# Attention: two row maxima in every step, weighted sums in column halves, another place for the output's transposes

## What was changed

In every one of the 8 steps PE now computes two maxima, one before and one after the scores; before, steps 0 to 6 had two and the last pair came after step 7. The weighted sum of a key tile, except that of the first tile of a group, is computed in two halves of 256 queries, and the halves are put in consecutive places: for the tiles 1 and 2 into two steps, for the last tile around the second maximum of the next group's step 0. The output's transposes move from behind the first weighted sum in step 2 to between the scores and the second maximum, and DVE's output step moves from after maximum 5 to after maximum 4. The ring of probability tiles grows from 4 to 8. Some register loads in the sparse layers name bounds.

```diff
@@ sparse layers
-                        before = sp.value_load(table[0:1, bass.ds(e + (2 * P - (RE - 1)), 1)])
+                        before = sp.value_load(table[0:1, bass.ds(e + (2 * P - (RE - 1)), 1)], min_val=0, max_val=n_tiles)
...
@@ attention
-    LEAD, QR = 2, 4
+    LEAD, QR, PR = 2, 4, 8
...
-        prob = [sb(f"prob{i}", [P, 2, N]) for i in range(QR)]
+        prob = [sb(f"prob{i}", [P, 2, N]) for i in range(PR)]
...
-                def weigh(G, k, tt):
-
-                    if tt == 0 and not (known(G) and G == 0):
-                        pe.wait_ge(oT_ready, G)
+                def weigh(G, k, tt, part, parts):
+
                     if tt == 0:
+                        if not (known(G) and G == 0):
+                            pe.wait_ge(oT_ready, G)
                         pe.wait_ge(val_ready, G + 1)
-                    pe.wait_ge(p_ready, G * STEPS + (2 * tt + 2))
+                    if part == 0:
+                        pe.wait_ge(p_ready, G * STEPS + (2 * tt + 2))
+                    cols = slice(part * (N // parts), (part + 1) * (N // parts))
                     for head in range(GQ):
-                        last = nc.tensor.matmul(o_bank[head * VW:(head + 1) * VW, :], val[k % RING][:, tt, :],
-                                                prob[(2 * tt + head // 2) % QR][:, head % 2, :], start=(tt == 0), stop=(tt == NT - 1))
-                    last.then_inc(pv_done, 1)
+                        last = nc.tensor.matmul(o_bank[head * VW:(head + 1) * VW, cols], val[k % RING][:, tt, :],
+                                                prob[2 * tt + head // 2][:, head % 2, cols], start=(tt == 0),
+                                                stop=(tt == NT - 1 and part == parts - 1))
+                    if part == parts - 1:
+                        last.then_inc(pv_done, 1)
...
                     for n in range(STEPS):
-                        if ahead and n < STEPS - 1:
+                        if ahead:
                             maximum(G + LEAD, (k + LEAD) % QR, 2 * n)
                         if n == 4 and not final:
                             transpose_maxima(G + 1, (k + 1) % QR)
...
+                        if n == 0 and not first:
+
+                            weigh(G - 1, (k - 1) % QR, NT - 1, 0, 2)
+                        if n == 2 and not first:
+                            transpose_output(G - 1, (k - 1) % QR)
+                        if ahead:
                             maximum(G + LEAD, (k + LEAD) % QR, 2 * n + 1)
-
-                        if n == 0 and not (known(G) and G == 0):
-                            weigh(G - 1, (k - 1) % QR, NT - 1)
-                        if n and n % 2 == 0:
-                            weigh(G, k, n // 2 - 1)
-                        if n == 2 and not (known(G) and G == 0):
-                            transpose_output(G - 1, (k - 1) % QR)
-                    if ahead:
-                        maximum(G + LEAD, (k + LEAD) % QR, MAXES - 2)
-                        maximum(G + LEAD, (k + LEAD) % QR, MAXES - 1)
+                        if n == 0 and not first:
+                            weigh(G - 1, (k - 1) % QR, NT - 1, 1, 2)
+                        if n == 2:
+                            weigh(G, k, 0, 0, 1)
+                        if n >= 4:
+                            weigh(G, k, n // 2 - 1, n % 2, 2)
...
-                        act.wait_ge(pv_done, G * NT + (n // 2 - 1))
-                    nc.scalar.activation(prob[n % QR][:, :, :], s_bank[n % RING][:, :, :], ACT.Exp).then_inc(p_ready, 1)
+                        act.wait_ge(pv_done, G * NT + (n // 2 - 3))
+                    nc.scalar.activation(prob[n][:, :, :], s_bank[n % RING][:, :, :], ACT.Exp).then_inc(p_ready, 1)
...
-                        if n == 5 and not (known(G) and G == 0):
+                        if n == 4 and not (known(G) and G == 0):
                             output(G - 1, (k - 1) % QR)
```

More of the change, by code:

```diff
@@ L1241, in _ @@
                     if j > 2 and not static:
-                        new = pool.value_load(table[0:1, 2 * P + NE + j:2 * P + NE + j + 1])
+                        new = pool.value_load(table[0:1, 2 * P + NE + j:2 * P + NE + j + 1], min_val=0, max_val=16)
                         pool.wait_ge(added[(j - 1) % 2], new + landed(j - 1))
@@ L1262, in expert @@
                         return half(j, k), k // 2 % RE
-                    e = pe.value_load(table[0:1, bass.ds(j, 1)])
-                    place = pe.value_load(table[0:1, bass.ds(j + P, 1)])
+                    e = pe.value_load(table[0:1, bass.ds(j, 1)], min_val=0, max_val=NE - 1)
+                    place = pe.value_load(table[0:1, bass.ds(j + P, 1)], min_val=0, max_val=RE - 1)
                     return e, place
@@ L1805, in body @@
                             pe.wait_ge(k_in[b], 16 * (len(K_PART) + 1))
+                    first = known(G) and G == 0
                     for n in range(STEPS):
-                        if ahead and n < STEPS - 1:
+                        if ahead:
                             maximum(G + LEAD, (k + LEAD) % QR, 2 * n)
@@ L1814, in body @@
                             scores(G + 1, (k + 1) % QR, 0)
-                        if ahead and n < STEPS - 1:
-                            maximum(G + LEAD, (k + LEAD) % QR, 2 * n + 1)
-                        if n == 0 and not (known(G) and G == 0):
-                            weigh(G - 1, (k - 1) % QR, NT - 1)
-                        if n and n % 2 == 0:
-                            weigh(G, k, n // 2 - 1)
-                        if n == 2 and not (known(G) and G == 0):
-                            transpose_output(G - 1, (k - 1) % QR)
-                    if ahead:
-                        maximum(G + LEAD, (k + LEAD) % QR, MAXES - 2)
-                        maximum(G + LEAD, (k + LEAD) % QR, MAXES - 1)
+                        if n == 0 and not first:
[3 more added lines that the diff above has]
+                        if ahead:
+                            maximum(G + LEAD, (k + LEAD) % QR, 2 * n + 1)
+                        if n == 0 and not first:
[4 more added lines that the diff above has]
+                            weigh(G, k, n // 2 - 1, n % 2, 2)
                 groups(pe, body)
-                weigh(GROUPS - 1, QR - 1, NT - 1)
+                for part in range(2):
+                    weigh(GROUPS - 1, QR - 1, NT - 1, part, 2)
                 transpose_output(GROUPS - 1, QR - 1)
@@ L1835, in exponentials @@
                     act.wait_ge(s_ps, G * STEPS + (n + 1))
-                    if not (known(G) and G * STEPS + n < QR):
-                        act.wait_ge(pv_done, G * NT + (n // 2 - 1))
-                    nc.scalar.activation(prob[n % QR][:, :, :], s_bank[n % RING][:, :, :], ACT.Exp).then_inc(p_ready, 1)
+                    if not (known(G) and G * STEPS + n < PR):
+                        act.wait_ge(pv_done, G * NT + (n // 2 - 3))
+                    nc.scalar.activation(prob[n][:, :, :], s_bank[n % RING][:, :, :], ACT.Exp).then_inc(p_ready, 1)
                 def copy_maxima(G, k):
```

## What the kernel has to compute

```python
def _L1_xattn_ref(q, k, v):
    B, S, E = q.shape
    H, KV = (NUM_Q_HEADS, NUM_KV_HEADS)          # 32, 8
    D = E // H                                   # 16
    G = H // KV                                  # 4
    qh = q.reshape(B, S, KV, G, D).transpose(0, 2, 3, 1, 4)
    kh = k.reshape(B, S, KV, D).transpose(0, 2, 1, 3)
    vh = v.reshape(B, S, KV, D).transpose(0, 2, 1, 3)
    scores = jnp.einsum('bkgsd,bktd->bkgst', qh, kh) / math.sqrt(D)
    weights = jax.nn.softmax(scores, axis=-1)
    out = jnp.einsum('bkgst,bktd->bkgsd', weights, vh)
    return out.transpose(0, 3, 1, 2, 4).reshape(B, S, E)
...
x = x + _L1_xattn_ref(_layernorm(x, axis=-1), ctx_512, ctx_512)
```

## Baseline

| | value |
|---|---|
| time, median of 3 | 2224.22 us (2222.45 to 2226.09) |
| the profiled execution | span 2219.4 us, 33593 instructions; of its own time no record is kept beside the three above |
| PE busy | 1828.5 us (82%) |
| DVE busy | 1457.5 us (66%) |
| ACT busy | 1049.0 us (47%) |
| POOL busy | 881.8 us (40%) |
| of 1350 to 1450 us, in the attention: PE, DVE, ACT busy | 89.47, 75.02, 64.16 us |
| TensorE clock granted from 1350 to 1650 us | 1.00 of full speed |

### Its profile

How to read it: one execution, slowest core, us unless ns; L and a number is a source line. 1 busy time by engine, 2 the same in 40 slices (tenths; PEclk the granted TensorE clock), 3 DMA queues, 4 the chain that set the end, 5 groups by cost and what they waited for, 6 DMA issues and landing times. The chain is left out here.

```text
span 2219.4 us, 33593 instructions
## 1 busy us (share of the span) xinstructions
PE 1828.5 (82%) x8271; PEld 893.2 (40%) x8272; DVE 1457.5 (66%) x3126; ACT 1049.0 (47%) x1893; POOL 881.8 (40%) x949
## 2 busy tenths in 40 slices
PE   4689777997439999999963498898899429999997
PEld 2344343444425555555532122222222414444453
DVE  5888887778565655555536477777775675555554
ACT  5587777776413332232315166666667422222222
POOL 5476577666014545555534011111111013444442
PEclk8699998999759999999985599999999759999999
DMA  5111221111637889887647811111111627898984
GB/s 143 53 39 51 75 64 43 39 53 48 216 85 164 180 202 239 189 213 164 111 63 223 139 49 52 46 48 53 53 53 31 231 79 181 226 227 231 229 230 73
DMA packets 202081, 271.15 MB, mean 122 GB/s; under 512 B 83485, under 2 KB 121853, under 8 KB 200957
## 3 DMA queue, kind: packets, MB, share of 16 engines
q1 hardware_dynamic: 156315, 166.52, 24.6%
q0 software_dynamic: 38544, 97.02, 21.9%
q10 hardware_dynamic: 7121, 6.44, 1.5%
HBM read 200.25 MB, written 69.17 MB: 121 GB/s over the span
## 5 line engine op out<-in xcount | busy, mean ns | idle before, releaser
L1890 DVE TENSOR_REDUCE a_negmax<-a_m 128x1 f32<-128x512 f32 x512 | 328.0, 686 | 110.6 <-PE a_m L1747 109.0
L291 POOL TENSOR_TENSOR g_near<-g_mask,g_tb 128x512 f32<-128x512 f32 x256 | 322.6, 1282 | 100.0 <-DVE g_emin L545 99.0
L1839 ACT ACTIVATE a_prob<-a_s 128x1024 f32<-128x1024 f32 x256 | 260.6, 1021 | 143.0 <-PE a_s L1758 134.6
L1282 PE MATMUL f_gu_bank<-f_wgu,f_xT 128*128 x768 | 269.0, 493 | 6.7 <-issue 3.5
L1747 PE MATMUL a_m<-a_kT,a_qT 112*128 (+1 forms) x512 | 198.6, 399 | 72.2 <-DVE a_negmax L1890 38.9
L374 PE MATMUL g_pt<-g_ident,g_p 128*128 128x128 f32 x1024 | 173.2, 298 | 89.8 <-DVE g_pT L554 84.5
L1248 POOL DMA_INDIRECT out<-f_y,f_ids x96 | 151.0, 1573 | 223.3 <-DMA out<-f_y,f_ids 174.2
L1282 PE MATMUL s_gu_bank<-s_wgu,s_xT 128*128 128x512 f32 x512 | 232.2, 596 | 2.3 <-ACT s_xT L1334 1.6
L475 ACT ACTIVATE g_p<-g_e,g_emin 128x512 f32<-128x512 f32 x256 | 183.5, 717 | 97.1 <-DVE g_emin L545 96.4
L374 PEld LDWEIGHTS g_pt<-g_ident,g_p 128*128 128x128 f32 x1024 | 121.9, 150 | 220.1 <-DVE g_pT L554 146.9
L554 DVE COPY g_pT<-g_pt 128x512 f32<-128x512 f32 x256 | 175.3, 685 | 44.9 <-PE g_pt L374 43.5
(11 more groups left out here) (294 smaller groups left out, 2800.7 us busy)
## 6 DMA issues: line engine op xcount, KB each, us to landing
s_wgu<-in_L_ffn_w_gate_up SPq DMA_DIRECT2D x32, 1024.0 KB, 7.5
f_wgu<-in_L_ffn_gate_up_proj SPq DMA_DIRECT2D x32, 768.0 KB, 5.8
s_wd<-in_L_ffn_w_down SPq DMA_DIRECT2D x32, 512.0 KB, 4.1
a_qT<-q_parts SPq DMA_DIRECT2D x217, 64.0 KB, 2.2
g_tb<-neighbours SPq DMA_DIRECT2D x8, 1536.0 KB, 7.6
f_wd<-in_L_ffn_down_proj SPq DMA_DIRECT2D x32, 384.0 KB, 5.7
q_parts<-p_part SPq DMA_DIRECT2D x48, 128.0 KB, 2.3
g_tb<-neighbours SPq DMA_DIRECT2D x8, 512.0 KB, 4.2
```

The costliest lines, as they stand in the source:

```text
L291: pool.tensor_tensor(near[:, n % LAG, :], mask[slot][:, local % NT, :], t_all[k % SLOTS][:, local // NT, :], ALU.add).then_inc(near_ready, 1)
L1282: last = nc.tensor.matmul(gu_bank[k % TR][:, 0:F], xT[k % TR][:, c, :], wgu[:, bass.ds(place, 1), c, :].rearrange("p a f -> p (a f)"), sta ...
L1839: nc.scalar.activation(prob[n % QR][:, :, :], s_bank[n % RING][:, :, :], ACT.Exp).then_inc(p_ready, 1)
L1890: V.tensor_reduce(negmax[k % RING][:, st, head:head + 1], m_bank[n % RING][:, :], X_AXIS, ALU.max, negate=True).then_inc(m_read, 1)
```

## Forecast, written ahead of the run

The prediction took PE and DVE holding each other up in the attention as the bound. With 1.2 us off each of 30 groups, 36 us in all, it forecast 2188 us, range 2172 to 2217 us.

## On the chip

The edit hardly moved the run time (-0.26%).

| | before | after |
|---|---|---|
| time, median of 10 runs each | 2223.34 us (2218.94 to 2226.09) | 2216.51 us (2213.39 to 2222.06) |
| profiled execution: its own time; span | not recorded; 2219.4 us | 2213.82 us; 2212.0 us |
| instructions in the trace | 33593 | 35367 |

The ratio is 0.9974, with a 95% interval of 0.9962 to 0.9987. The kernel became faster by 0.26%, some 7 us, where 36 us were forecast.

The account below looks back on a forecast made before the run.

Parts of the forecast that it names:

- the bounds on register loads I count as nothing: Sparse layers: naming ranges on the register loads was put at no cost, 0 us of the forecast.
- PE and DVE hold each other up: Attention: neither engine is full; DVE idles 3.6 us of a 14.51 us group, and PE ends all of it.
- DVE would still wait there: Attention, step 2: DVE still waits for the output's transposes, but its output work now covers the whole sum behind them.
- 1.2 us off a group: Attention: saving per group, applied to the 30 of 32 groups with maxima ahead, 36 us in all.
- A half sum: Attention, PE: half a weighted sum estimated at 0.58 us, since 0.16 us of weight loading is paid again.
- walked through PE's old and new order: Attention: start-to-start distances added up, giving 14.1 us a group for the old order and 13.05 for the new.
- 0.12 us after its reduction ends: Attention: when a bank of maxima was assumed free again for PE, used in adding up both orders.
- the maximum in front of a sum: Attention, PE: each maximum was put at 0.22 us, 16 of them in a group.
- a half costs as much as a whole: Strongest rival, attention: six halves at 1.00 us, group about 15.4 us, kernel 2251 us; slower had chance 0.11 overall.
- The maxima's DMA: Smaller rival loss, attention: it may come too late for the next group's first scores; no size or own chance given.
- the larger ring of probabilities: Attention: growing the ring was said to free no wait that the predictor saw; no gain counted.
- ACT has room: Attention: ACT was said to have room; no time was given for it.

## Review

### Why the prediction was wrong about the kernel, and in part right about the attention

The prediction forecast 2188 us, 36 us less than before; the kernel took 2216.51 us, 6.8 us less than the 2223.34 us of before (ratio 0.9974, 0.9962 to 0.9987).

**The main cause of the small gain: the bounds on the register loads in the first sparse layer.** The prediction said of them "the bounds on register loads I count as nothing", without a reason, and that is the step that failed. Put alone into the kernel before they made it 18.8 us slower (2241.14 us), and taken off the changed kernel they left the attention's gain of 22.4 us (2199.86 us against 2222.3). Of the 29 us by which the gain fell short, these bounds are some 19; the rest, within the noise of the runs, is that the attention gave less than the 36 us of the sum. The direct way is in TensorE's instruction stream. There each tile of the layer has two products, and ahead of each the sequencer loads two registers, some 0.3 us each. With bounds, each of the two is followed by a register operation of 151 ns and a test of 18 ns, all ahead of the product's first load of weights. Before, one such pair stood ahead of a gate-up product, and its other three tests, with operations of 46 ns, started behind its first load of weights: in the tile shown they were over at 902.8 us, while its loads of weights went on to 904.6. One pair takes 0.29 us of the stream, and the way from the first register load to the gate-up product's weights grew from 1.53 to 1.83 us. PE's wait in front of the gate-up products, whose loads of weights follow the last register operation by 0.05 us, rose from 46.4 to 65.5 us in 400 us, and 75 tiles were done there in the time of 79. With bounds on SyncE's and GpSimd's loads alone the kernel took 2224.37 us, no measurable difference, and with those on TensorE's alone 2247.33 us. That it is not the total number of tests is shown by the kernel without any of them on TensorE, 2215.81 us: six tests fewer in a tile saved 7.4 us, while going from six to four cost 18.8. What goes with the time is how many start ahead of a gate-up product: none, one and two, with 38.4, 46.4 and 62.8 to 65.5 us of waiting in front of the gate-up products.

Why the gate-up product pays and the down product does not (38.4 us of waiting after, 39.1 before) fits what runs ahead of each: during the eight gate-up matmuls, 0.32 us apart, and the transposes the sequencer has some 3 us to do the down product's register work (3.2 us from 907.56 to 910.79, from first load of weights to first load of weights, before); during the four down matmuls, 0.43 us apart, it has only 1.7 us for the next gate-up product's. This is argued from the rows, and no run lengthened the one or the other. After the change the last of the down product's tests starts 0.56 us, in the median of 75, before its first load of weights; in the tile that begins at 902.03 us it starts at 905.0, while the transposes' weights are loaded (904.83 to 905.30), and the down product's follow these by 0.12 us, at 905.42. The wait of the down products is almost all 0.24 us twice in each, between their own loads of weights.

**The attention's mechanism fits the rows, but its parts were not taken apart.** It was said that PE and DVE hold each other up, because a whole weighted sum keeps PE away for longer than two banks of maxima last, and that halves in every step would smooth this. A group went from 14.51 to 13.58 us, and PE's idle time before a maximum, in 300 us, from 31.1 to 5.9. DVE's idle time in front of its reductions fell from 56.2 us for 333 to 47.1 us for 354, or from 2.7 to 2.1 us a group. In front of the reciprocal, which waits for the output's transposes, it fell by more, from 17.5 us to 2.5, or from 0.85 to 0.11 us a group. The prediction said that DVE would still wait there; it hardly does. So a good part of the gain may come from the transposes' new place and not from the halves; the move, the halves and the maxima in every step were never run apart. Against the gain works that DVE's series of reductions became shorter: four in a row took 2.54 us, while two take 1.34 and a lone one 0.69, and the 16 of a group now cost 10.7 us instead of 10.3.

**Its size was too large.** The prediction took 1.2 us off a group, which was 0.93 us, so 28 us in 30 groups and not 36. A half sum was put at 0.58 us and measured 0.57, so the price of splitting was right. Two things made the 1.2 us too much. The prediction walked through PE's old and new order, adding up the distances from one start to the next, and got 14.1 and 13.05 us a group, which is 1.05 less; no row stands behind the other 0.15. For the walk a bank was taken to be free 0.12 us after its reduction ends, which no row shows; where a maximum waited for nothing else, its matmul started 0.06 us after that end (1561.45 to 1561.51 us before the change). And the maximum in front of a sum was mis-sized: 0.22 us was taken from a maximum followed by scores, but from a maximum to the sum behind it the trace shows 0.31 us (1566.57 to 1566.88 us). Of the seven whole or half sums in a group six follow a maximum, and the seventh was late by as much, 0.52 us behind the scores instead of 0.43. That is 0.6 us, and the 13.05 us become about 13.7; measured were 13.58. The same rest was in the old order, where the walk gave 14.1 us for a group of 14.5 with four sums, and it was left out as a common error although the new order has more of them. Behind the last maximum another 1.2 us went (19.1 us from there to the last sum before, 20.3 after); that the last groups, which have no maxima ahead, pay for the halves is argued from this.

That 2216.51 us still lies inside the forecast's range of 2172 to 2217 us is luck: nothing in the range stood for the bounds, and with the bounds off the kernel lay well inside it, at 2199.86.

**The rivals.** That a half costs as much as a whole did not happen: a half took 0.57 us, a whole 1.00. (Six halves 0.42 us dearer, added to the walk's 13.05 us, would make 15.6 us a group, where 15.4 was stated.) The maxima's DMA did not come too late: in the group shown the next group's first scores follow 0.22 us behind their maximum (1569.00 to 1569.22 us), the same distance as in the other steps. That the larger ring of probabilities frees nothing, and that ACT has room, was neither contradicted nor tested by itself.

### What to carry to other kernels

Read every line of a diff as instructions in some engine's stream, also one that only declares a range: ask where the instruction lands, and whether that engine is the one that bounds the stage. In this kernel register work between matmuls was nearly hidden (at most 7.4 us in a layer of 96 tiles), while 0.29 us more ahead of each product lengthened the layer by 18 us (484.9 to 502.8), though its tests had become fewer. A change of several parts needs a run for each part, or what a part gave stays open, as it does here for the attention. When a walk through an order comes out short of the measured period, find the missing distance before using it on an order that has more of it.

### What the runs showed of the hardware

A load of one register from a table in SBUF took TensorE's sequencer some 0.30 us (before and after 295 to 297 ns at the least and 303 to 305 in the median, at times about 1 us: 1098 ns at the longest). The register operation ahead of the first test of a loaded register took 151 ns (with bounds, ahead of every test at a load), that of the other tests of the same register 46 to 51 ns; it took 151 ns for the second of two tests too, when both loads had gone before. The test itself took 18 ns, and operation and test together 0.29 us of the stream.

Splitting an fp32 product of four heads side by side, 32 columns of weights each, into halves of 256 streamed columns cost little: from the sum's first load of weights to the next weights 1.00 us for the whole (1562.48 to 1563.48 us, before), 0.57 us for a half (1566.88 to 1567.45 us, after).
